# Input tiles stored as four contiguous blocks and loaded by four transfers each

## What was changed

Each input is handed to the kernel as (8 tiles, 4 units, 128 rows, 1024 pixels): a tile is four contiguous blocks of 512 KiB, each with 128 rows of 4 KiB. Four transfers load a tile, one a block, and each adds 16 to the slot's semaphore, so the counts waited for are four times as high. Both the stream of the first stage and the ten loads of the second are changed; the stores are not.

```diff
         def loads(n):
-            return 16 * (n // STREAM + 1)
+            return 16 * UNITS * (n // STREAM + 1)
         def place_loads(i):
...
-            return 16 * (stage1 + again)
+            return 16 * UNITS * (stage1 + again)
...
+            def load_units(b, t, s):
+                for u in range(UNITS):
+                    sp.dma_start(slots[:, s, u * UNIT:(u + 1) * UNIT], items[b][t, u])\
+                        .then_inc(x_landed[s], 16)
             def load(b, t):
                 n = b * TILES + t
                 wait(sp, pooled_done, n - STREAM + 1)
                 wait(sp, squared, n - STREAM + 1)
-                sp.dma_start(slots[:, n % STREAM, :], tile_rows(item_rows[b], t))\
-                    .then_inc(x_landed[n % STREAM], 16)
+                load_units(b, t, n % STREAM)
...
             def reload(i):
                 own, t = ORDER[i]
-                s = SLOT_OF[i]
-                sp.dma_start(slots[:, s, :], tile_rows(item_rows[B - OWN + own], t))\
-                    .then_inc(x_landed[s], 16)
+                load_units(B - OWN + own, t, SLOT_OF[i])
...
-    items = [nc.dram_tensor(f"item{i}", (CH, H, W), F32, kind="ExternalInput").ap() for i in range(B)]
+    items = [nc.dram_tensor(f"item{i}", (TILES, UNITS, P, UNIT), F32, kind="ExternalInput").ap() for i in range(B)]
```

More of the change, by code:

```diff
@@ L102, in program @@
 def program(nc, items, w_qkv_t, w_proj, w_proj_t, consts, out):
-    item_rows = [x.rearrange("c h w -> c (h w)") for x in items]
     out_rows = [out[i].rearrange("c h w -> c (h w)") for i in range(OWN)]
@@ L1290 @@
     from concourse.bass_utils import run_bass_kernel_spmd
-    x = np.ascontiguousarray(x)
+    x = np.ascontiguousarray(
+        np.asarray(x).reshape(B, TILES, P, UNITS, UNIT).transpose(0, 1, 3, 2, 4))
     def columns(v):
```

## The computation

```python
def _L0_conv_ref(x, w_qkv, temperature, w_proj, bn_gamma, bn_beta):
    xr = x.reshape(b, c, 16, 4, 16, 4).mean(axis=(3, 5))
    qkv = jnp.einsum('bchw,oc->bohw', xr, w_qkv)
    q, k, v = jnp.split(qkv, 3, axis=1)
    q, k, v = (to_heads(q), to_heads(k), to_heads(v))   # 8 heads of 32, 256 positions
    q, k = _l2norm(q), _l2norm(k)
    attn = softmax(jnp.einsum('bhld,bhmd->bhlm', q, k) * temperature)
    out = jnp.einsum('bhlm,bhmd->bhld', attn, v)
    out = jax.image.resize(out, (b, 256, 64, 64), method='bilinear')
    out = jnp.einsum('bchw,oc->bohw', out, w_proj)
    mean, var = out.mean(axis=(0, 2, 3)), out.var(axis=(0, 2, 3))
    return (out - mean) * rsqrt(var + 1e-5) * bn_gamma + bn_beta

return x + _L0_conv_ref(_gn(x), ...)                    # _gn: 32 groups of 32 channels
```

## The kernel as it stood

| what | before |
|---|---|
| time, median of 3 runs | 1040.01 us (1039.76 to 1041.38) |
| span of the profiled execution, slowest core | 1033.1 us (cores 1024.3 to 1033.1) |
| PE / ACT / DVE / POOL busy | 82% / 76% / 73% / 63% |
| DMA packets, bytes | 25596, 329.43 MB |
| mean rate of DMA over the span | 319 GB/s |
| chain that ended last: DMA slots<-item | 37% of the span |

### One profiled run, no edit

One profiled execution on the slowest core, in us unless ns is written; L12 is line 12 of the kernel. 1 busy time (PEld: TensorE's weight loads), 2 busy tenths in 40 slices (PEclk: granted clock), 3 DMA queues, 4 the chain that ended last, 5 costly groups with the idle time before them and its releaser, 6 DMA issues.

```text
span 1033.1 us, 11733 instructions; the slowest of 8 cores (1024.3 to 1033.1 us)
## 1 busy us (share of the span) xinstructions
PE 851.0 (82%) x3874; PEld 517.3 (50%) x3874; DVE 749.1 (73%) x827; ACT 787.5 (76%) x1058; POOL 651.9 (63%) x647
## 2 busy tenths in 40 slices
PE   0055889898998899888898999989999999999970
PEld 0033455554655556555555555555565656655530
DVE  2255778796978788878888888778796846686760
ACT  3465787998889798969898989797996843568860
POOL 4477777777686778776878787777777410433310
PEclk9996788998889888979999888888987899999995
DMA  9999999999999999999999999999999433499998
GB/s 281 342 340 340 341 343 343 335 344 345 342 346 337 341 343 342 344 340 344 338 342 349 342 346 340 338 346 342 344 348 340 141 128 148 173 298 294 351 351 323
DMA packets 25596, 329.43 MB, mean 319 GB/s; under 512 B 2624, under 2 KB 3648, under 8 KB 6080
## 3 DMA queue, kind: packets, MB, share of 16 engines
q1 hardware_dynamic: 25536, 328.69, 93.2%
HBM read 295.12 MB, written 33.55 MB: 318 GB/s over the span
## 4 chain that ended last, share of the span: by engine, by line
DMA 37%; PE 26%; DVE 16%; POOL 6%; issue 5%; ACT 3%; SPq 2%; DVEq 1%; POOLq 1%; ACTq 0%
DMA slots<-item 37%; DVE slots L629 8%; PE ps L1268 6%; POOL slots L365 6%; PE ps L927 6%; PE ps L1031 2%; PE ps L1007 2%; PE ps L1229 2%; PE ps L980 2%; PE ps L995 2%; ACT slots L481 2%; SPq L285 2%; DVE neg_max L683 2%; PE ps L943 1%; DVE slots L691 1%
## 5 line engine op out<-in xcount | busy, mean ns | idle before, releaser
L481 ACT ACTIVATE slots<-slots 128x4096 uint8<-128x4096 f32 x128 | 476.0, 3730 | 57.5 <-DMA slots<-item 57.5
L365 POOL TENSOR_TENSOR slots<-slots 128x2048 f32<-128x2048 f32 x95 | 430.5, 4538 | 83.2 <-DMA slots<-item 77.5
L629 DVE TENSOR_REDUCE slots<-slots 128x256 f32<-128x2048 f32 (+1 forms) x128 | 361.5, 2828 | 38.0 <-POOL slots L365 37.9
L927 PE MATMUL ps<-slots 128*128 128x512 f32 x512 | 264.5, 652 | 2.9 <-POOL slots L407 2.9
L943 PE MATMUL ps<-slots 128*128 128x256 f32 x512 | 144.8, 420 | 5.5 <-POOL slots L407 5.5
L927 PEld LDWEIGHTS ps<-slots 128*128 128x128 f32 x512 | 98.1, 206 | 94.3 <-issue 93.6
L509 ACT ACTIVATE slots<-ps,neg_max 128x256 f32<-128x256 f32 x256 | 118.5, 487 | 25.2 <-DVE neg_max L683 13.6
L943 PEld LDWEIGHTS ps<-slots 128*128 128x128 f32 x512 | 101.7, 208 | 49.3 <-issue 32.9
L683 DVE TENSOR_REDUCE neg_max<-ps 128x4 f32<-128x1024 f32 x64 | 78.1, 1220 | 46.7 <-PE ps L980 46.5
L896 DVE TENSOR_TENSOR slots<-slots,ps 128x1024 f32<-128x1024 f32 x64 | 77.1, 1219 | 22.6 <-ACT ps L605 20.3
L605 ACT ACTIVATE ps<-ps,bn 128x1024 f32<-128x1024 f32 x64 | 75.4, 1178 | 22.8 <-PE ps L1268 17.6
(11 more groups left out here) (100 smaller groups left out, 940.4 us busy)
## 6 DMA issues: line engine op xcount, KB each, us to landing
slots<-item SPq DMA_DIRECT2D x138, 2048.0 KB, 25.2
out<-slots SPq DMA_DIRECT2D x14, 2048.0 KB, 29.7
out<-slots SPq DMA_DIRECT2D x8, 512.0 KB, 16.5
slots<-w_qkv_t SPq DMA_DIRECT2D x1, 3072.0 KB, 32.8
wp_t<-w_proj_t SPq DMA_DIRECT2D x1, 1024.0 KB, 20.4
wp_n<-w_proj SPq DMA_DIRECT2D x1, 1024.0 KB, 22.6
con<-tables SPq DMA_DIRECT2D x1, 460.0 KB, 5.6
```

What stands on the lines that cost most here:

```text
L365: pool.tensor_tensor(paired_rows[m % 2].rearrange("p (a r w) -> p a r w", r=2, w=W), rows[:, :, 0:2, :], rows[:, :, 2:4, :], ALU.add)\
L481: act.activation(junk[:, n % 2, :], slots[:, s, :], ACT.Square, bias=slots[:, s, 0:1], scale=-1.0, accum_out=sumsq[:, b % 2, t:t + 1]).the ...
L629: dve.tensor_reduce(dst, src, AX.XY, ALU.add).then_inc(pooled_done, 1)
L927: last = pe.matmul(bank(lc), lhsT=pooled[:, t, lc * P:(lc + 1) * P], rhs=w_t[:, t, 0:2 * TD], start=(t == 0), stop=(t == TILES - 1), skip_ ...
```

## On the chip

Run time went up by 2.2%.

| what | before | after |
|---|---|---|
| time, median | 1039.91 us (1039.76 to 1041.38, 4 runs) | 1062.09 us (1060.83 to 1063.11, 4 runs) |
| ratio, 95% interval | | 1.0221 (1.0194 to 1.0247) |
| span of the profiled execution, slowest core | 1033.1 us | 1061.0 us |
| median span of each die | 1027.9 and 1030.0 us | 1055.6 and 1055.6 us |

The kernel is slower by 22 us. The page of the kernel after has these lines on its transfers; the slices of GB/s are a fortieth of the span each.

The account below looks back on a forecast made before the run. The prediction took the input's transfers to bound the kernel in the first stage. To the timed 1040 us it added 0 for shorter rows and hidden issues and 2 us for completions: 1042 us, between 1024 and 1062.

Parts of the forecast that it names:

- The first stage is bound by the input's transfers, and its rate decides the end: First stage, to near 800 us: DMA engines always busy at 342 GB/s; a rate change there reaches the end almost whole.
- No consumer starts sooner: Consumers of a tile: each waits until all four blocks are in, none for a single block, so nothing starts sooner.
- Shorter rows cost nothing that shows: Input rows, 16 KiB to 4 KiB: 0 us, since the stretch with the weight load's 3 KiB rows ran at 354 GB/s.
- The extra issues are hidden: Issuing queue: 414 more issues, about 0.58 us each, about 239 us in all, disappear behind about three tiles of backlog.
- 2 us for 414 more completions: Completions of the 414 more input transfers: 2 us added to the timed 1040 us.
- Slower by 21 us if a completion took 50 ns unhidden: Slow side: each of 16 engines signals 414 more completions, at 50 ns unhidden adding 21 us; chance of slower 0.40.
- Faster by 12 us at the rate of the weight load: Bound stage, roughly 790 us: 1.5% of the 3.5% by which 354 exceeds 342 GB/s gives 1028 us; chance of faster 0.28.

## Looking back

### Why the prediction was wrong

The prediction added 2 us to 1040; the change cost 22. The main cause: each packet holds its DMA engine for about 8 to 9 ns beside the time for its bytes, and in the first stage of this kernel the DMA engines are the limit, so that time goes straight into the end. The change turns each packet of 16 KiB into four of 4 KiB. With packets of 4 KiB but one transfer a tile and the old order of addresses, the kernel still took 2.0% more than before (1066.36 us against 1044.18 us), and the changed kernel beside it 1.9% more (1064.84 us).

- The first stage is bound by the input's transfers, and its rate decides the end. This held. The DMA engines are busy all the time in both kernels, at 342.3 GB/s before and 330.2 after (the mean of the cores, from the packet records). A tile of 2 MiB takes 6.128 and 6.351 us at these rates, and 128 x 0.223 is 29 us. The transfer behind the last tile of the stage landed 27 us later (836.9 us against 809.8 us, medians of the cores), and the median span grew by 27 us. The timed runs grew by 22 us. The profiled execution of the kernel before, at 1033.1 us, was quicker than its timed runs: in every run that has both numbers the time is 1.7 to 2.2 us above the slowest core's span, and the fastest time of that kernel was 1039.76 us. A second trace of the changed kernel had the stage's end at 830.7 us, 21 us later than before.
- No consumer starts sooner, as each waits until all four blocks are in. This held: the wait of GpSimd for the input didn't shrink (77.5 us before, 104.4 us after).
- Shorter rows cost nothing that shows. This is the step that failed: it put the size of the rows at 0 us in the sum, and the packets' records make it some 25 us. It rested on one window of 9 us, from 26 to 35 us, that had 354 GB/s while the attention weights came in by rows of 3 KiB. The load ran from 23.5 to 35.4 us by its packets' records, and the window was cut inside it. With its ends the same load shows no gain. This is the kernel before, with the granted clock, the DMA share and GB/s last:

```profile
23.50:35.50 12.00, 0.00 (x0) 0.00 (x0) 3.54 (x3) 3.80 (x2) 4.51 (x1) 1.00 1.03 337
36.00:48.00 12.00, 0.00 (x0) 0.00 (x0) 0.85 (x2) 3.80 (x2) 4.50 (x1) 1.00 0.99 341
```

  The stretch of the weights has 337 GB/s at a DMA share of 1.03, the input rows behind it 341 at 0.99; divided by the share, 327 and 344. A DMA share of 1.04 in the short window was the warning: more packet time was booked there than it had room for. The same trace could have priced the step. Its packets of 1 KiB, 3 KiB and 4 KiB take 46, 121 and 159 ns at their shortest, and 16 KiB takes 611 where four of 4 KiB take 636. With 24 more packets of an engine and tile that is 200 ns, and 128 tiles make 26 us.
- The extra issues are hidden. This held in the time, though not in the size. An issue was put at 0.58 us, 239 us for the 414 more; the median was 0.33 us before and 1.21 us after, the issues of the input took 67 us in all before and 780 us after, and in the chain of waits the queue rose from 2% to 25%. That share isn't a cost: with packets of 4 KiB in one transfer a tile the queue has 0% of the chain, and the time is that of the change. With the four blocks loaded by one transfer the issues took 382 us in place of 780, and nothing came back. The chain of the changed kernel, from 400 us on, shows how it gets there (start us, us, what):

```profile
401.71 1.14 SPq L282
402.84 0.04 issue
402.89 1.04 SPq L282
403.93 0.04 issue
403.97 0.61 SPq L282
404.58 0.04 issue
404.62 3.51 SPq L282
```

  With the DMA engines full (share 1.00), a chain that passes from one DMA issue to the next in this way doesn't follow a queue that starves them. That the queue is kept back by them is the likely reading; the trace doesn't name what it waits for.
- 2 us for 414 more completions. No row gave this figure, but it held as far as can be seen. A completion takes 9 ns of its engine, and 3 more a tile make 128 x 27 ns = 3.5 us at most. With the four blocks loaded by one transfer the kernel wasn't faster (1067.47 us against 1064.84 us).
- Slower by 21 us if a completion took 50 ns unhidden, again without a row. The size came out, 22 us, and the cause didn't: the completions take 9 ns, and the packets of data make up the loss. It was a right number by a wrong road, and it would have misled the next step: to load the blocks by fewer transfers, which gains nothing.
- Faster by 12 us at the rate of the weight load. It fell with the window it was read from.

The Trainium skill's page "DMA: Bandwidth & Descriptors", section "Why small descriptors are slow (HBM only)", names a fixed overhead of about 3 cycles for each packet, and the section "Specifications" has 512 B as the least transfer for full rate. The traces agree that there is a fixed time for each packet, here 8 to 9 ns, but at 4 KiB it still takes 3.5% of the rate of a stream that is always full (342 to 330 GB/s). The section "Specifications" also gives about 358 GB/s of HBM for a core. If a ceiling of that kind alone set the pace here, the fixed time would hide behind it, and it did not.

### What to carry to other kernels

Where a stage keeps the DMA engines at share 1.00, count the packets and not only the bytes: each costs its engine a fixed time, here 8 to 9 ns, which took 1% of the rate for 8 KiB in place of 16, 3 to 4% for 4 KiB and 7% for 2 KiB. Price a layout by the records of packets of several sizes in the trace at hand, taking the shortest time of each size, rather than by the rate of one short window; and distrust a window whose DMA share is over 1. If a layout in blocks is wanted for another reason, whether one transfer or four load a tile hardly matters, as long as the DMA engines stay full (1067.47 and 1064.84 us).

### What the runs showed of the hardware

- The shortest time of a packet was 84 ns for 2 KiB, 159 for 4 KiB, 309 for 8 KiB and 611 for 16 KiB: about 27.3 bytes a ns and 8 to 9 ns for the packet (the step from 16 to 8 KiB alone gives 7). Whether that time is spent in the engine or on the way to HBM isn't shown.
- What packets took above that was the same for 16 KiB of data whatever their size from 4 KiB up, 149 to 154 ns, a quarter of the shortest time. So it adds to the fixed time and doesn't absorb it. What it comes from wasn't tried; all 8 cores stream at once in every run here.
- The median time that an issue held the issuing queue was 0.33 us for a tile of 2 MiB in packets of 16 KiB, 1.21 us for a block of 512 KiB in packets of 4 KiB, 2.27 us for a tile of 2 MiB in packets of 4 KiB, and 6.22 us for one in packets of 2 KiB, all with the DMA engines full.
